# Cross-attention and expert block on eight cores: other token tiles, gate-up jobs and loads, denominators by one product, and the rest part of each context on VectorE

## What was changed

- The token tiles are cut anew: the single rows 0 and 1 stand first and three pairs follow, so the last tile holds rows 6 and 7 and the last but one holds rows 4 and 5. In the tail the work of tile `NT - 2` is gone but for `route(NT - 2, 2)`.
- 13 gate-up jobs stand in the loop and 4 in the tail (before: 17 in the loop). Jobs at `hc` 0 come ahead of the denominators.
- The first four weight pieces are asked for at steps (0, 4), (1, 0), (1, 2) and (1, 4); the two heads of context 1 are asked for after the small loads; the heads of later contexts, and their sums on ScalarE, move to steps 0 and 1. Down pieces 0 and 1 are asked for after pieces 2 to 5.
- The attention output is no longer copied by ScalarE. VectorE reads PSUM in four masked instructions and makes both the numerators (`own[:, 0]`) and the denominators (`own[:, 1]`); one product with one swap matrix replaces two swap products and the one that added `o_extra`.
- The rest part of contexts 2 to 7 is subtracted on VectorE, ahead of the output of context `u - 1`, where it was on GpSimd.

```diff
-TILES = ((0, S), (S, TT), (S + TT, TT), (S + 2 * TT, TT), (S + 3 * TT, S))
+TILES = ((0, S), (S, S), (TT, TT), (2 * TT, TT), (3 * TT, TT))
-LAST_OF = (0, 2, 4, 6, 7)
+LAST_OF = (0, 1, 3, 5, 7)
-JOB_STEPS_OF = {2: (4, 5), 3: (0, 4, 5), 4: (0, 4, 5), 5: (0, 4, 5), 6: (0, 4, 5), 7: (0, 4, 5)}
+JOB_STEPS_OF = {2: (4, 5), 3: (0, 5), 4: (0, 5), 5: (0, 5), 6: (0, 5), 7: (0, 4, 5), B: (0, 5, 0, 5)}
...
@@ sync: loads
             load_tail(1)
-            load_head(1, 0)
-            load_head(1, 1)
...
+            load_head(1, 0)
+            load_head(1, 1)
-            loads = [((-1, STEPS), 0, (load_piece, r)) for r in range(RAW)]
+            loads = [(((0, 4), (1, 0), (1, 2), (1, 4))[r], 1, (load_piece, r)) for r in range(RAW)]
             loads += [(job_steps[r - RAW], 1, (load_piece, r)) for r in range(RAW, JOBS)]
-            loads += [(job_steps[JOBS - RAW + wd_slot(p)], 1, (load_down, p)) for p in range(2)]
-            loads += [((b - 3, 3 + k), 0, (load_head, b, k)) for b in range(2, B) for k in range(KH)]
+            loads += [((b - 3, k), 0, (load_head, b, k)) for b in range(2, B) for k in range(KH)]
-            for p in (2, 3, 6, 7, 4, 5):
+            for p in (2, 3, 4, 5, 1, 0, 6, 7):
                 load_down(p)
@@ gpsimd
-                    if hc == 0 and u + 1 < B:
-                        context_lo(u + 1)
-            token_roots(NT - 2, False)
@@ scalar
-            def save_output(b):
-                act.wait_ge(pv_done, (b + 1) * TC)
...
-                nc.scalar.copy(o_sb[:, b % 2], o_psum).then_inc(o_saved, 1)
+                if hc == 0 and u + 2 < B:
+                    sum_head(u + 2, 0)
+                if hc == 1 and u + 2 < B:
+                    sum_head(u + 2, 1)
-                if hc in (3, 4) and u + 2 < B:
-                    sum_head(u + 2, hc - 3)
@@ scalar, tail
-            save_output(B - 1)
+            gate_up_saved(JOBS - 3)
             silu_shared()
             for i in range(FIN):
                 silu_part(i)
+                if i < FIN - 1:
+                    gate_up_saved(JOBS - 2 + i)
             nc.scalar.activation(warm[:], ident[0:1, 0:1], ACT.Exp)
-            tokens_turned(NT - 2)
-            exp_logits(NT - 2)
@@ vector
+            def masked(i, y):
+                return side_sb[:, (i + y) % 2:(i + y) % 2 + 1]
             def attention_output(b):
+                if b:
+                    dve.wait_ge(pv_done, (b + 1) * TC)
+                    for i in (1, 0):
+                        ins = nc.vector.scalar_tensor_tensor(out=own[:, i], in0=o_psum[:, 0], scalar=masked(i, 0), in1=o_extra[:, b, i],
+                                                             op0=ALU.mult, op1=ALU.add)
+                    step(ins)
+                    for i in (1, 0):
+                        nc.vector.scalar_tensor_tensor(out=own[:, i], in0=o_psum[:, 1], scalar=masked(i, 1), in1=own[:, i],
+                                                       op0=ALU.mult, op1=ALU.add).then_inc((o_saved, den_ready)[i], 1)
...
-                step(nc.vector.scalar_tensor_tensor(out=own[:], in0=o_sb[:, b % 2, 0], scalar=side_sb[:, 0:1], in1=o_extra[:, b, 0],
-                                                    op0=ALU.mult, op1=ALU.add))
-                step(nc.vector.scalar_tensor_tensor(out=own[:], in0=o_sb[:, b % 2, 1], scalar=side_sb[:, 1:2], in1=own[:],
-                                                    op0=ALU.mult, op1=ALU.add))
             def side(u, hc):
                 v = u + 1
+                if hc == 0 and v < B:
+                    dve.wait_ge(cT_hi_ready, v + 1)
+                    nc.vector.tensor_tensor(cT_lo[:, v % 2], ctx_tail[:, v % TAILS], cT_hi[:, v % 2].bitcast(F32), ALU.subtract
+                                            ).then_inc(cT_ready, 1)
                 if hc == 0:
                     attention_output(u - 1)
@@ vector, tail
+            route(NT - 2, 2)
             attention_output(B - 1)
-            token_first(NT - 2)
...
-            token_second(NT - 2)
...
-            route(NT - 2, 0)
             hidden_part(2)
-            route(NT - 2, 1)
             hidden_part(3)
-            route(NT - 2, 2)
@@ tensor
             def denominators(b):
-                pe.wait_ge(o_saved, b + 1)
+                pe.wait_ge(den_ready, b + 1)
                 token_bank_next(den_read, b + 1)
-                swap_products(o_sb[:, b % 2], o_extra[:, b]).then_inc(den_psum, 1)
+                mm(den_bank, swap_sb[:], own[:, 1], start=True, stop=True).then_inc(den_psum, 1)
@@ tensor, tail
+            gate_up(JOBS - 3)
             denominators(B - 1)
+            gate_up(JOBS - 2)
             project_output(NT - 1)
-            turn_tokens(NT - 2)
-            logits(NT - 2)
+            gate_up(JOBS - 1)
+            gate_up(JOBS)
             turn_hidden(0)
             turn_tokens(NT - 1)
             logits(NT - 1)
```

More of the change, by code:

```diff
@@ L102, in build @@
         bv_cols = sb("bv_cols", [128, KH, TT])
-        swap_sb = sb("swap_sb", [128, 2, 128])
+        swap_sb = sb("swap_sb", [128, 128])
         bo_bc = sb("bo_bc", [TT, H])
@@ L130, in build @@
         room_b = sb("room_b", [128, 2 * NT * H])
-        room_c = sb("room_c", [128, 2 * KH * (TT + S)])
+        room_c = sb("room_c", [128, 4 * KH * TT])
         room_r = sb("room_r", [128, 4 * KH * KP], F32R)
@@ L153, in build @@
         g_ctx = room_b[:, 0:KH * KP].rearrange("p (k t) -> p k t", k=KH)
-        clean_a = room_c[:, 0:KH * (TT + S)].rearrange("p (j t) -> p j t", j=KH)
-        clean_m = room_c[:, KH * (TT + S):].bitcast(I32).rearrange("p (j t) -> p j t", j=KH)
+        clean_a = room_c[:, 0:2 * KH * TT].rearrange("p (j t) -> p j t", j=KH)
+        clean_m = room_c[:, 2 * KH * TT:].bitcast(I32).rearrange("p (j t) -> p j t", j=KH)
         cT_hi = place(room_r, 2 * KH * KP).rearrange("p (b k t) -> p b k t", b=2, k=KH)
@@ L171, in build @@
         p_sb = room_p[0:KC + 1, 0:3 * NH * S].rearrange("p (b r j x) -> p b r j x", b=3, r=ROW_TILES, j=KH)
-        o_sb = room_b[:, 1664:1664 + 4 * PR].rearrange("p (b y x) -> p b y x", b=2, y=2)
         o_extra = sb("o_extra", [128, B, 2, PR])
-        own = sb("own", [128, PR])
+        own = sb("own", [128, 2, PR])
         rden = sb("rden", [128, PR])
@@ L229, in build @@
         s_psum, exp_done, p_ready, pv_done, o_saved = (sem(n) for n in ("s_psum", "exp_done", "p_ready", "pv_done", "o_saved"))
-        den_psum, den_read, aoT_ready = sem("den_psum"), sem("den_read"), sem("aoT_ready")
+        den_ready, den_psum, den_read, aoT_ready = sem("den_ready"), sem("den_psum"), sem("den_read"), sem("aoT_ready")
         bv_ready, bias_psum, bias_saved = sem("bv_ready"), sem("bias_psum"), sem("bias_saved")
@@ L238, in build @@
         hT_psum, hT_saved, y_half = sem("hT_psum"), sem("hT_saved"), sem("y_half")
-        g_step, g_qT, g_copied, g_den = sem("g_step"), sem("g_qT"), sem("g_copied"), sem("g_den")
+        g_step, g_qT = sem("g_step"), sem("g_qT")
         g_loaded, g_c_hi, g_c, g_k_psum, g_k, g_v_psum, g_v, g_q, g_s_psum, g_exp, g_p, g_pv, g_saved = (
@@ L279, in logit_bank @@
         def logit_bank(t, rows):
-            return PS[0:rows, T_BANK, 384:384 + E] if t != NT - 2 else PS[0:rows, O_BANK, 0:E]
+            return PS[0:rows, T_BANK, 384:384 + E]
         def chunk_rows(c):
@@ L326, in build @@
         TILES_OF_QUERIES = ((1,), (2,), (3, 4))
-        QUERIES = (slice(0, S), slice(S, FIRST), slice(FIRST, FIRST + TT), slice(FIRST + TT, TOK))
-        QUERIES_OF = (0, 1, 1, 2, 2, 3, 3, 3)
+        QUERIES = (slice(0, S), slice(S, TT), slice(TT, 2 * TT), slice(2 * TT, TOK))
+        QUERIES_OF = (0, 1, 2, 2, 3, 3, 3, 3)
         def gu_bank(job):
@@ L460, in _ @@
             place_queries(1, 1, qbd_ready)
+            pool.wait_ge(small_in, 16 * 12)
+            nc.gpsimd.tensor_tensor(x_sb[:], x_sb[:], beta_bc[:].unsqueeze(1).to_broadcast([TT, NT, H]), ALU.add
+                                    ).then_inc(xb_ready, 1)
             def general():
@@ L475, in _ @@
             nc.gpsimd.tensor_copy(bv_cols[:], bv_sb[:].unsqueeze(2).to_broadcast([128, KH, TT])).then_inc(bv_ready, 1)
[L477 to L481, removed]
             def token_roots(t, first):
@@ L487, in _ @@
                 for hc in range(STEPS):
-                    if hc == 0 and u + 1 < B:
-                        context_lo(u + 1)
-                    if u == 1 and hc == 0:
-                        shift_tokens()
                     t = finished_tile(u - 2)
@@ L625, in first_side @@
                 if hc == 1:
-                    turned_saved(2, QUERIES[1], token_columns(TT))
+                    turned_saved(2, QUERIES[1], token_columns(S))
                     values(0, 1)
@@ L639, in first_side @@
                 if hc == 5:
-                    turned_saved(4, QUERIES[3], token_columns(TT + S))
+                    turned_saved(4, QUERIES[3], token_columns(2 * TT))
                     values(1, 1)
@@ L692, in _ @@
                 first_side(2 * c + 1)
```

(56 more changed lines are left out.)

6 lines of the change are left out of this document (removed).

## The program it belongs to

```python
# attention over the context (16 heads of 16), then a normalised, scaled residual
q, k, v = nan_clean(proj(layernorm(x), Wq)), nan_clean(proj(ctx, Wk)), nan_clean(proj(ctx, Wv))
scores = clip(q @ k.T / sqrt(16), -50, 50); scores = where(attend, scores, -10000); scores = clip(scores, -50, 50)
probs = softmax(scores); probs = probs / (probs.sum(-1) + 1e-8)
delta = clip(rs, 0, 0.3) * nan_clean((probs @ v) @ Wo.T + bo)
x = x + layernorm(delta) * gamma + beta
# experts: 64, grouped top-6 per token, each expert takes at most 48 tokens in token order; one shared expert
t = layernorm(x).reshape(448, 256)
w, ids = grouped_topk(sigmoid(t @ gate_w), bias)
y = routed_moe(t, w, ids, w_gate, w_up, w_down) + silu(t @ ws_gate) * (t @ ws_up) @ ws_down
return x + y
```

## Where the time went without the edit

| what | before |
| --- | --- |
| time, median of 3 runs | 186.15 us |
| time of the profiled execution, and its span on the slowest core | 186.95 us, 184.9 us |
| spans of the 8 cores | 181.5 to 184.9 us |
| busy: TensorE, VectorE, ScalarE, GpSimd | 146.8, 113.5, 91.4, 33.7 us |
| DMA moved, mean rate | 34.23 MB, 185 GB/s |
| TensorE waits for line 791 (norm of a token tile), 45 to 185 us | 6.3 us in 4 waits |
| TensorE waits for line 930 (the last choice of experts) | 2.6 us in 1 wait |
| chain that ended last, shares of the span: TensorE, VectorE, issue, GpSimd | 18%, 9%, 4%, 3% |

### Its profile

The page is one execution under the profiler, slowest core; times in us unless marked ns, Lnnn a source line. Parts: engine busy times, 40 slices in busy tenths (PEclk is TensorE's granted clock), DMA queues, the critical chain, the costliest instruction groups (busy, mean ns, idle before and its releaser), DMA issues. The chain is left out here.

```text
span 184.9 us, 4545 instructions; the slowest of 8 cores (181.5 to 184.9 us)
## 1 busy us (share of the span) xinstructions
PE 146.8 (79%) x1816; PEld 108.4 (59%) x1816; DVE 113.5 (61%) x348; ACT 91.4 (49%) x157; POOL 33.7 (18%) x39
## 2 busy tenths in 40 slices
PE   0648980699895699999998999998999434949990
PEld 0547860598664589578568568567564223815660
DVE  2864374502895991787673597494677898866100
ACT  2236744229349247756946946945453942510000
POOL 5331310200900420400420220132000212000000
PEclk9999998559999659999999999999999975675999
DMA  6891476999955411793698896393189997000000
GB/s 122 244 285 70 128 196 164 342 320 319 310 184 136 150 50 14 241 297 129 213 327 269 266 307 234 100 284 132 21 300 350 315 307 248 0 4 0 0 4 23
DMA packets 11166, 34.23 MB, mean 185 GB/s; under 512 B 2124, under 2 KB 5396, under 8 KB 11140
## 3 DMA queue, kind: packets, MB, share of 16 engines
q1 hardware_dynamic: 10294, 33.84, 58.6%
q10 hardware_dynamic: 846, 0.05, 0.4%
HBM read 33.83 MB, written 0.06 MB: 183 GB/s over the span
## 5 line engine op out<-in xcount | busy, mean ns | idle before, releaser
L542 ACT ACTIVATE room_p<-PS,sc_bias,sc_scale 125x896 f32<-125x896 f32 (+1 forms) x24 | 26.3, 1097 | 9.6 <-PE PS L1165 9.4
L1147 PE MATMUL PS<-room_r,room_w 128*128 128x376 f32 x96 | 24.0, 395 | 4.4 <-DVE room_r L944 2.6
L1156 PE MATMUL PS<-room_w,room_r 128*125 128x256 f32 (+1 forms) x144 | 23.8, 316 | 0.0
L1147 PEld LDWEIGHTS PS<-room_r,room_w 128*128 128x128 f32 x96 | 18.9, 222 | 8.0 <-issue 4.9
L426 POOL TENSOR_TENSOR rstd<-var_eps,neg_half 112x1 f32<-112x1 f32 (+2 forms) x13 | 9.0, 692 | 77.7 <-DVE var_eps L786 77.7
L855 DVE TENSOR_SCALAR room_p<-room_p 125x896 f32<-125x896 f32 (+1 forms) x24 | 21.3, 897 | 3.0 <-ACT room_p L542 2.6
L1286 PE MATMUL PS<-w_raw,ownT 128*64 128x384 f32 x128 | 23.1, 495 | 0.0
L1156 PEld LDWEIGHTS PS<-room_w,room_r 128*125 128x125 f32 (+1 forms) x144 | 20.5, 210 | 1.5 <-issue 0.6
L1165 PE MATMUL PS<-q_bd,k_sb 32*125 32x112 f32 (+1 forms) x384 | 18.5, 310 | 2.4 <-issue 1.5
L522 ACT ACTIVATE room_x<-room_x 128x1125 f32<-128x1125 f32 x16 | 18.4, 1151 | 0.0
L834 DVE TENSOR_SCALAR room_x<-head_sum,keep 128x2 f32<-128x2 f32 x8 | 1.8, 228 | 26.4 <-ACT room_x L522 26.4
(11 more groups left out here) (148 smaller groups left out, 219.1 us busy)
## 6 DMA issues: line engine op xcount, KB each, us to landing
w_raw<-in_wgu SPq DMA_DIRECT2D x16, 768.0 KB, 8.8
room_x<-in_head SPq DMA_DIRECT2D x16, 562.5 KB, 5.3
w_raw<-in_wd SPq DMA_DIRECT2D x4, 768.0 KB, 8.2
room_x<-in_tail SPq DMA_DIRECT2D x8, 375.0 KB, 8.1
room_x<-in_wd SPq DMA_DIRECT2D x2, 768.0 KB, 9.3
room_p<-in_wd SPq DMA_DIRECT2D x2, 768.0 KB, 13.3
x_sb<-in_x SPq DMA_DIRECT2D x1, 448.0 KB, 10.0
room_a<-in_wq SPq DMA_DIRECT2D x1, 256.0 KB, 3.1
```

Source lines behind the costliest of these rows:

```text
L542: return nc.scalar.activation(p[0:rows].rearrange("p r j x -> p r (j x)"), score_banks(rows), ACT.Exp, bias=sc_bias[0:rows, b, chunk:chunk ...
L1147: ins = mm(PS[:, j, 0:KP], w, c, start=(i == 0), stop=(i == len(terms) - 1))
L1156: ins = mm(dst, x, w, start=(i == 0), stop=(i == len(terms) - 1))
```

## Expected

The prediction took TensorE to be the limit in the loop and a VectorE chain in the tail. Its terms summed as 186.15 - 5.8 - 4 - 3.5 - 2 + 2 = 173 us, range 167 to 179.

## Timing with the edit

New time over old: 0.963, so faster.

The changed kernel takes 179.51 us, the median of 4 runs (178.44 to 182.19), where the kernel before took 186.32 beside it (185.26 to 186.55). The ratio is 0.963, with a 95% interval of 0.956 to 0.970: faster by 3.7%, or 6.8 us. The forecast was 173 us with a range of 167 to 179.

A forecast was written before the change was run, and what follows sets the result against it.

The forecast's parts named there:

- the move of four gate-up jobs: In the loop: four of the gate-up jobs, 1.44 us each on TensorE, move behind the loop, saving 5.8 us.
- The denominators: In the loop: one product replacing the swap products saves some 0.6 us over each of seven contexts, 4 us.
- that of the tail: Behind the last weighted values: routing (about 3.8 us), norm steps and root (about 1.7) leave, 2 us returns; net gain 3.5.
- The early step: Between 30 and 45 us, DMA engines full and TensorE partly idle: four weight pieces leave that stretch, saving 2 us.
- The 2 us given back for the fuller VectorE: In the loop: the subtraction and PSUM reads fill VectorE by some 1.6 us per context, costing 2 us of gain.
- The rival of a slower kernel: Subtraction ahead of attention output stalls in-order VectorE 2 to 3 us in six contexts, ending at 188 us; slower: 0.05.

## Review

### Why the direction was right and the size was not

The change made the kernel faster by 6.8 us (186.32 to 179.51), where 13 had been forecast. The main cause of the gain is the move of four gate-up jobs out of contexts 3 to 6, where TensorE has no idle time, into the tail, where it waits for VectorE. With all 17 jobs back in the loop, and the loads of their weights with them, the kernel took 185.11 us: the move is worth 5.6 us by the times (4.7 by the ratios to the kernel before, run beside each). Contexts 3 to 6 took 5.2 us more together, and the stretch behind the last context was 37.4 us without the four jobs and 37.0 with them. The forecast had 5.8 us for it. That step held.

The denominators (one product with one swap matrix in place of two and an added one) had been put at 0.6 us for each of seven contexts. In a full context they take TensorE 0.85 us in the trace before and 0.25 in the one after, so the 0.6 held there. With the old token tiles and everything else changed, contexts 3 to 6 took 49.8 us together; the kernel before took 58.3, of which the four jobs are 5.2 by the run above. That leaves 3.3 us over four contexts, of which the denominators are 2.4. They were not put back alone. The forecast counted contexts 1 and 2 in too, where TensorE waits and its work is not the limit.

The step that failed is that of the tail: "The routing of tile NT - 2 leaves it, about 3.8 us", with a net gain of 3.5 us. The tail did get shorter, by 4.6 us: 2.9 up to the last positions, and 1.7 behind them, which was not forecast, because there the clock no longer fell behind a wait. But the norm, logits and routing of rows 4 and 5 had not gone, they had moved into context 7, and the forecast took it for granted that the loop would hide them there. It does not. Context 7 has no keys and values of a next context to project. Before the change it was 9.0 us of TensorE work and nothing else; now it takes 13.2 us, and the 4.2 us more are nearly all that the tail had gained. Putting back the old tiles (and their groups of queries) shows it: context 7 fell to 9.3 us, contexts 1 to 6 took 3.2 us less, the stretch behind the last context grew by 5.1 to 42.1, and the kernel took 177.65 us, 1.9 less than the changed one. So the new tiles brought no gain where 3.5 us had been forecast, and of the 6.5 us between the forecast and the changed kernel this one step is 5.4. The rest of the sum comes out well without it, at 9.8 us of gain (5.8 + 4 + 2 - 2); the kernel with the old tiles is 9.5 us under the kernel before, run beside it. That agreement is in part luck, for the start gained more than forecast and context 1 gave back what was not in the sum.

The 4.2 us of context 7 are 3.1 us of waits and 1.7 us of jobs at the lower clock behind them, less 0.6 us of other work, above all the cheaper denominators. Filling the gap in TensorE's work did not help. With two jobs moved into the wait, TensorE finished context 7 after 9.6 us on the slowest core instead of 13.2, and then waited 2.8 us for VectorE, which was still routing that tile; the sums of the last output were ready only 0.5 us earlier, the lower clock behind the new wait took that back, and the time stayed at 179.11 us. So it is the chain on VectorE that the tail has to wait for, and not a lack of work on TensorE. How much of it is only VectorE's order, in which the output of the last context stands behind a routing that it does not need, stays open. The mistake could have been seen in the trace of before: a stretch in the middle of the loop (18.00 us of 18.00 busy) was taken for the whole loop.

The Trainium skill, in "Perfetto Trace Analysis" under "Optimization Strategy", says that a kernel can have several regimes with different busiest engines, and that work may be interleaved across them. The trace agrees for the jobs: they went from a regime of TensorE into one of VectorE, a gain of 5.6 us. The tile's chain went the other way, from the tail into a last context that has too little TensorE work to cover it, and brought nothing.

The early step (2 us, from the weight pieces that leave the crowded stretch between 30 and 45 us) came out near its size, but not in its place. With the old order of the first loads the kernel took 181.07 us, 1.6 more, which the intervals do not separate from noise; most of it was in context 1 (19.3 us against 18.1). Of the 4.9 us by which context 0 ended sooner, 4.5 were there with the old order of the first loads as well. What else changed there is the order on VectorE: the clean-up of the norm no longer stands behind a wait for the sums of context 1, and TensorE's wait ahead of the turned rows fell from 4.7 to 2.6 us in the traces. This was not tried alone, so the cause of the 4.5 us is not shown.

Not forecast at all was what context 1 gives back, 3.9 us (14.2 to 18.1). With the old tiles and query groups it is 1.1 less. The rest is only partly settled: TensorE waits 3.1 us for the denominators of context 0, where it waited 0.7, and runs its next groups at the lower clock level (2.23 us for six key products that take 1.28 at the full clock). With the virtual key of context 2 (made from ScalarE's sums; VectorE writes it, and the cast and the subtraction wait for it) written earlier, the wait was 2.5 us and context 1 took 15.9 us on the three cores whose clock stayed up in it. The low stretch then turned up in the next context, and the gain in time was not clear of noise.

The 2 us given back for the fuller VectorE were not needed: with the subtraction on GpSimd again the kernel took 179.08 us, the same as 179.51. The instruction takes 0.93 us on VectorE and 1.78 on GpSimd; the forecast said about 1. The Trainium skill, "GPSIMD Engine Reference", section "Performance versus the Vector engine", gives a ratio of 1.96 for a two-input add of 2048 columns, and this case's 1.9 for 752 agrees. The move of the subtraction to VectorE bought nothing: in context 1 it delays the denominators by 1.3 us and brings the keys only 0.3 us forward.

The rival of a slower kernel, in which the subtraction ahead of the attention output stalls VectorE by 2 to 3 us in each context, did not come about: from context 3 on TensorE waits for neither. In context 1 the subtraction did hold up the denominators, by the 1.3 us above, and context 2 took 0.5 us less with it on GpSimd.

### What to carry to other kernels

Work that leaves the tail has not left the kernel. Follow it to where it lands, and ask of that very iteration, not of a typical one, whether anything is left there to hide it; a last iteration that has nothing to prefetch is half tail already. When a gap on the busiest engine is filled and the time stays, look at where the wait turned up next: here behind a chain on another engine, and that chain, or its place in the engine's program, is what to shorten or to move. Independent matmuls, by contrast, were good filling for a tail that is bound by a vector chain: four jobs of 1.4 us cost nothing there.

### What the runs showed of the hardware

The lower clock level follows the idle time. In the loop's full stretches the granted clock was 1.00. In context 7, behind waits of 2.60 and 0.53 us, it came to 0.87 on average, and two jobs took 4.47 us instead of 2.80. Where jobs filled that wait, context 7 ran at 1.00, and the low stretch showed after the next wait instead (2.39 us for a job of 1.51). A wait of TensorE on this kernel so costs more than its own length; the excess was 1.7 us there.

The same shows at the end. Before, TensorE waited 2.65 us for the last choice of experts; from there to the end of the first 24 products of the down projection the granted clock was 0.61, and the stretch took 8.2 us. In the changed kernel TensorE had worked for 5.2 us without a wait before the same point (at the lower level), the clock rose to 0.98 behind it, and the stretch took 6.7 us.
